# Forming the norms of non-target source rows in the edge stage instead of in layer 2 of a graph kernel

## The chip, the cores and the metric

The kernel runs on one core of a Trainium2 chip. The metric is the device time of one execution in microseconds. Before the change it is 2775.62 us, the median of three runs (2773.23 to 2778.85).

## What is computed

There are 100,000 nodes with 32 features each and 50,000 edges from `src` to `dst`, sorted by `dst`. Three rounds of averaging over incoming edges are followed by a norm; then two small networks run over every edge, their outputs are summed per node, a third network runs over the nodes, and a second norm follows.

```python
edge_index = jnp.stack([src, dst])
# _L0: three times x = segment_sum(x[src], dst) / max(count, 1); final = sum of x's / 4
x = _layernorm(x + _L0_gnn_ref(x, edge_index, 3), axis=-1)
# _L1, with x_past = x[src], x_future = x[dst]:
#   flow_fwd = relu(relu([x_future, x_past, attr] @ W1f + b1f) @ W2f + b2f), summed over dst
#   flow_bwd = relu(relu([x_past, x_future, attr] @ W1b + b1b) @ W2b + b2b), summed over src
#   result   = relu(relu([fwd_sum, bwd_sum] @ W1n + b1n) @ W2n + b2n)
x = _layernorm(x + _L1_gnn_ref(x, edge_index, edge_attr_16, ...), axis=-1)
```

A node that is the target of no edge has a mean of zero in every round, so its first norm is that of its own row of `x`, scaled.

## The kernel before

The edges are padded to NCH = 98 chunks of 512 (P = 128 partitions, U = 4 edges on each). Nodes lie in NBLK = 784 blocks of 128, in NG = 49 groups of 16 blocks; a group corresponds to two chunks. The engines' programs are written out by hand, each in order, and meet by semaphores (`wait_ge`, `hold`, `then_inc`).

`front()` holds the preparation and the three layers as one loop over n = 0 to 293, with k, c = divmod(n, NCH). GpSimd gathers rows by indirect DMA: in layer 1 (k = 0) four per chunk from `x` into a ring of 49 buffers (L411), in layers 2 and 3 two per chunk from `means` (L428), since only sources that are themselves targets ("active") have anything to fetch there. It runs up to GATHERS = 8 chunks ahead, and starts a layer only when all groups of the layer before are stored. VectorE spreads a chunk's rows over its windows (`products`, L706), TensorE multiplies by one-hot lanes that ScalarE builds (L892, L1038, L1043), and VectorE adds the banks into `node_sums` (`adds`, L724). SP stores each finished group to `means` and a block of zeros to `backward` (L964, L966). In layer 1 SP also keeps each chunk's gathered rows of `x` in DRAM, `rows0` (`keep`, L930).

In layer 2 the norm of sources that are no targets is formed beside this, one group of two chunks at a time: SP loads two chunks of `rows0` into `x_in` (L950), VectorE centres them (`centre0`, L771 and L773), ScalarE squares (L1059), VectorE sums (`spread0`, L778), ScalarE takes the root (L1063), VectorE inverts, multiplies by `inactive` (1 where the source is no target, else 0) and scales (`finish0`, L783, L785, L788), and SP stores the group to `y0_rows` (L970). In VectorE's program `centre0` and `finish0` stand between `products(n)` and `adds(n - 1)` of even chunks, `spread0` in the odd ones. In layer 3 the same engines form the norm of the nodes themselves (L738 to L757).

`edges_fast()` is the edge stage, a loop over the 98 chunks. For each chunk SP loads, in this order: the place row `at` (L1676), four windows of node rows `y_win` (L1681), `slot_at` (L1684), the stored norms of sources that are no targets into the middle columns of `feat` (L1687), the edge attributes (L1694), and the row of source ids (L1697). GpSimd gathers the norms of active sources (`y_src`, L1709) and adds the results to `backward` by four adding scatters (L1719); it takes chunk n's gathers and then chunk n - 4's scatters. VectorE's body for chunk c is: `split_rest` and `split_lo` of c - 1 with `unpack_hots` of c + 1 between them, `add_windows` of c - 2 with the one-hots of c, `src_rest` (L1769) of c + 1, `pick_blocks` (L1782) and `y_split_rest` (L1787) of c + 2, `src_lo` (L1774) of c + 1, `same_ids` (L1851) of c, `y_split_lo` (L1792) of c + 2, and `targets` (L1838 to L1846) of c - 1, which makes the list `put_src` that the scatters of c - 1 read. ScalarE converts between them, copies the transposed features (`feat_t`, L2017), applies the hidden layer (L2025), and copies the sums (`take_sums`, L1982) once the scatters of two chunks earlier have landed. TensorE transposes `feat`, puts the active sources into the transposed bank (L1948), picks the targets' rows (L1899), and runs the networks and the sums.

`nodes_out()` is the node stage: a loop over the 49 groups.

Of the kernel before, what the change touches and what calls it, by code (L numbers as in the profile page):

```python
# [5 lines left out]
ALU = mybir.AluOpType  # L6
ACT = mybir.ActivationFunctionType
# [7 lines left out]
P = 128  # L15
U = 4
# [72 lines left out]
def gnn(nc, x, src, dst, edge_attr, W1f, b1f, W2f, b2f, W1b, b1b, W2b, b2b, W1n, b1n, W2n, b2n, out):  # L89
# [62 lines left out]
    y0_rows = dram("y0_rows", [P, NCH, U * D], F32)  # L152
# [6 lines left out]
    with ExitStack() as ctx:  # L159
# [38 lines left out]
        flag = sb("flag", [1, 1], I32)  # L198

# [29 lines left out]
        def front():  # L229


            with ExitStack() as lctx:
# [64 lines left out]
                inactive = tmp("inactive", [P, TILES])  # L297
                eps0 = tmp("eps0", [P, 1])
# [10 lines left out]
                def fsem(name):  # L309
# [15 lines left out]
                (slot_ready, z0_ready, sq0_ready, var0_ready, rs0_ready, y0_ready, lch) = (fsem(n) for n in (  # L325
                    "slot_ready", "z0_ready", "sq0_ready", "var0_ready", "rs0_ready", "y0_ready", "source_chain"))
                kept = [fsem(f"kept{q}") for q in range(GATHERS)]
                r0_in, y0_stored = [fsem(f"r0_in{h}") for h in range(2)], [fsem(f"y0_stored{h}") for h in range(2)]
# [43 lines left out]
                with nc.Block() as block:  # L372
# [61 lines left out]
                    def _(dve):  # L434
# [314 lines left out]
                        def finish(g):  # L749
# [3 lines left out]
                            dve.wait_ge(inverted, NG + g + 1)  # L753
                            if g < 2:
                                dve.wait_ge(y0_stored[h], 16 * (NG // 2 + (h == 0)))
# [4 lines left out]
                        lchain = Chain(dve, lch, 2)  # L760
                        HB = GB // 2

                        def half_wide(t):
                            return t[:, 0:HB].unsqueeze(2).broadcast_to([P, HB, D])

                        def centre0(g):

                            h = g % 2
                            lchain.body(g)
                            dve.wait_ge(r0_in[h], 16 * (g // 2 + 1))  # L770
                            lchain.step(v.tensor_reduce(avg[:, 0:HB], x_in[h][:, 0:HB, :], AX, ALU.add))  # L771
                            hold(dve, y0_ready, g)
                            v.scalar_tensor_tensor(out=z[:, 0:HB, :], in0=half_wide(avg), scalar=-1.0 / D,  # L773
                                                   in1=x_in[h][:, 0:HB, :], op0=ALU.mult, op1=ALU.add).then_inc(z0_ready, 1)

                        def spread0(g):
                            dve.wait_ge(sq0_ready, g + 1)
                            v.tensor_reduce(var[:, 0:HB], sq[:, 0:HB, :], AX, ALU.add).then_inc(var0_ready, 1)  # L778

# [1549 lines left out]
```

## Time and profile before

| | |
|---|---|
| median of three runs | 2775.62 us |
| profiled execution | 2773.29 us |
| its span on the core | 2770.6 us |
| VectorE busy | 2068.3 us (75%) |
| GpSimd busy | 1815.5 us (66%) |
| TensorE busy | 1754.2 us (63%) |
| ScalarE busy | 1218.5 us (44%) |

The page of the profile divides the span into shares per engine. A stage has its own limit, so the timeline (instructions in order of time) and the waits (who waited for whom) are read stage by stage. In the rows, POOL is GpSimd, DVE is VectorE, ACT is ScalarE, PE is TensorE, and SPq is the queue of SP. "<-issue" marks idle time in which the profile shows nothing that was waited for.

### The profile page before, as it was taken

Reading aid. Unit: us, or ns where it says so; the run is one execution under the profiler, and the core shown is the slowest. Engines: PE = TensorE matmul, PEld = TensorE weight load, DVE = VectorE, ACT = ScalarE, POOL = GpSimd, SP = SyncE. Lnnn points to the kernel's source line nnn. Section 1 sums busy time; section 2 is a strip of 40 time slices with the busy share of each in tenths; the row PEclk is TensorE's granted clock in tenths of the full one; section 3 lists DMA queues with packets and bytes.
Section 4 is the critical chain, followed back from the end, with each engine's and each line's share of the span. In section 5 each row is a group of like instructions: output and inputs, shape, how many; then the busy total and the mean of one; then the engine's idle time right before and its main releaser. Section 6 shows DMA issues by size and latency. Waiting matters only on the chain. (4 is left out here: it accounts for less than half of the span.)

```text
span 2770.6 us, 60786 instructions
## 1 busy us (share of the span) xinstructions
PE 1754.2 (63%) x18555; PEld 1214.2 (44%) x18555; DVE 2068.3 (75%) x5735; ACT 1218.5 (44%) x2851; POOL 1815.5 (66%) x1491
## 2 busy tenths in 40 slices
PE   0333446644555545555468887888788777848886
PEld 0222335543333323222245555555555555536664
DVE  4988987744667768888877776777777777738887
ACT  0079149963444434444433333333333333316654
POOL 5977637776777155444258888888888888863332
PEclk9999997765556555555588888777888878869998
DMA  1034214443444344444456555555565555537775
GB/s 43 3 86 109 69 42 128 128 124 91 127 127 130 127 101 110 104 109 111 106 119 103 86 96 88 89 95 85 87 98 89 95 84 87 99 61 184 191 189 128
DMA packets 595154, 286.07 MB, mean 103 GB/s; under 512 B 402688, under 2 KB 519272, under 8 KB 595024
## 3 DMA queue, kind: packets, MB, share of 16 engines
q1 hardware_dynamic: 396172, 236.05, 31.8%
q0 software_dynamic: 87808, 22.57, 11.3%
q10 hardware_dynamic: 111044, 26.04, 4.8%
q8 instruction: 43, 0.70, 0.1%
q14 instruction: 87, 0.71, 0.1%
HBM read 174.55 MB, written 109.91 MB: 103 GB/s over the span
## 5 line engine op out<-in xcount | busy, mean ns | idle before, releaser
L892 PE MATMUL bank<-spread,lanes 128*128 128x128 f32 (+1 forms) x1568 | 542.9, 510 | 447.9 <-ACT lanes L1043 217.3
L1719 POOL DMA_INDIRECT backward<-h_sums,h_put_src x392 | 676.0, 1724 | 135.9 <-issue 104.8
L892 PEld LDWEIGHTS bank<-spread,lanes 128*128 128x128 f32 x1568 | 362.7, 291 | 627.4 <-ACT lanes L1043 516.1
L411 POOL DMA_INDIRECT ring<-in_x_dram,src_get x392 | 448.0, 1143 | 188.7 <-issue 164.2
L724 DVE TENSOR_TENSOR node_sums<-node_sums,bank 128x128 f32 (+1 forms) x784 | 276.6, 353 | 111.7 <-issue 19.6
L428 POOL DMA_INDIRECT late<-means,get_c x196 | 189.0, 964 | 242.8 <-DVE spread L706 125.3
L1709 POOL DMA_INDIRECT h_y_src<-y_rows,get_c x196 | 202.9, 1035 | 108.6 <-issue 108.2
L1955 PE MATMUL bank<-h_feat_t,w1e 128*128 128x512 f32 x196 | 143.9, 824 | 171.5 <-ACT h_feat_t L2017 171.5
L428 POOL DMA_INDIRECT ring<-means,get_c x196 | 197.2, 1006 | 72.6 <-issue 59.4
L1043 ACT ACTIVATE lanes<-off,one 128x256 f32<-128x256 f32 (+1 forms) x294 | 170.2, 579 | 76.6 <-PE bank L892 67.7
L1840 DVE SCALAR_TENSOR_TENSOR h_later<-h_sums,h_twice,h_away 128x4 f32<-128x4 f32 x98 | 21.9, 223 | 209.3 <-ACT h_sums L1982 208.8
L1948 PE MATMUL bank<-h_unpack,h_s_part 128*32 128x512 bf16 x588 | 177.1, 447 | 0.0
L1982 ACT COPY h_sums<-bank 128x132 f32<-128x132 f32 x98 | 26.3, 268 | 303.6 <-DMA backward<-h_sums,h_put_src 303.3
L1899 PEld LDWEIGHTS bank<-h_y_hi,h_pick 128*128 128x128 bf16 x1568 | 120.3, 97 | 77.4 <-issue 77.4
L1590 DVE TENSOR_SCALAR h_hot<-steps,hot_at 128x512 bf16<-128x512 f16 x392 | 151.5, 388 | 0.0
L1899 PE MATMUL bank<-h_y_hi,h_pick 128*128 128x32 bf16 x1568 | 130.2, 179 | 27.9 <-DVE h_y_lo L1792 26.3
L1599 PE MATMUL bank<-h_hi,h_hot 128*128 128x32 bf16 x1568 | 134.5, 183 | 15.6 <-DVE node_sums L1607 15.0
L2112 POOL COPY s_fb<-node_sums 128x512 f32 (+1 forms) x49 | 33.6, 686 | 168.4 <-PE bank L2139 159.8
L1913 PE MATMUL bank<-w2e,h_hid 128*128 128x64 f32 x784 | 132.2, 323 | 5.6 <-ACT h_hid L2025 5.6
L1599 PEld LDWEIGHTS bank<-h_hi,h_hot 128*128 128x128 bf16 x1568 | 125.5, 100 | 19.4 <-DVE node_sums L1607 16.3
L1599 PE MATMUL bank<-h_lo,h_hot 128*128 128x32 bf16 x1568 | 133.9, 183 | 0.0
L1599 PE MATMUL bank<-h_mid,h_hot 128*128 128x32 bf16 x1568 | 133.9, 183 | 0.0
(293 smaller groups left out, 5310.6 us busy)
## 6 DMA issues: line engine op xcount, KB each, us to landing
means<-node_sums SPq DMA_DIRECT2D x98, 256.0 KB, 2.2
backward<-zeros SPq DMA_DIRECT2D x98, 256.0 KB, 2.7
h_y_win<-y_lanes SPq DMA_DIRECT2D x392, 64.0 KB
h_rows<-src_padded SPq DMA_DIRECT2D x98, 256.0 KB
node_sums<-lane_dram SPq DMA_DIRECT2D x49, 256.0 KB
y_rows<-y_out SPq DMA_DIRECT2D x49, 256.0 KB, 2.2
y_lanes<-y_out SPq DMA_DIRECT2D x49, 256.0 KB, 3.0
h_at<-place_dram SPq DMA_DIRECT2D x98, 128.0 KB
```

The lines of the kernel that those rows point to most:

```text
L411: pool.indirect_dma_start(ring[n % RING][:, u, :], None, x, bass.IndirectOffsetOnAxis(get[SRC][:, n, u:u + 1].bitcast(U32), 0)).then_inc(g ...
L428: pool.indirect_dma_start(row[:, j, :], None, means[k - 1], bass.IndirectOffsetOnAxis(get_c[:, CW * c + j:CW * c + j + 1].bitcast(U32), 0) ...
L724: v.tensor_tensor(out=o, in0=o, in1=bank[n % 2][:, u * w * D:(u + 1) * w * D].rearrange("p (m d) -> p m d", m=w), op=ALU.add).then_inc(add ...
L892: ins = nc.tensor.matmul(bank[h][:, u * w:(u + 1) * w], lanes[h][:, u, :], spread[h][:, u * w:(u + 1) * w], start=True, stop=True)
L1043: nc.scalar.activation(lanes[h][:, 0:t, :], off[:, 0:t, :], ACT.Relu, bias=one[:, 0:1], scale=-1.0).then_inc(lanes_ready, 1)
L1590: return nc.vector.tensor_scalar(hot[:, u, :], steps[:, :], hot_at[:, bass.ds(c, 1), u:u + 1].squeeze(1), None, ALU.is_equal)
L1599: ins = nc.tensor.matmul(banks[u // 2][:, at:at + w], hot[:, u, m * P:(m + 1) * P], part[:, u, 0:w], start=(i == 0), stop=(i == len(parts) ...
L1709: pool.indirect_dma_start(y_src[n % AHEAD][:, j, :], None, means[2], bass.IndirectOffsetOnAxis(get_c[:, CW * n + j:CW * n + j + 1].bitcast ...
L1719: pool.indirect_dma_start(backward[u // 2], bass.IndirectOffsetOnAxis(ix_put[m % 2][:, u:u + 1].bitcast(U32), 0), sums[m % 2][:, u, 0:D], ...
L1899: ins = nc.tensor.matmul(y_bank[:, u * D:(u + 1) * D], pick[h][:, m, u * P:(u + 1) * P], part[:, u, m, :], start=(m == i == 0), stop=(m == ...
L1948: ins = nc.tensor.matmul(bank[h][3 * D:, :], part[:, a, :], unpack[h][:, a, :], start=(a == i == 0), stop=(a == CW - 1 and i == 2))
L1955: nc.tensor.matmul(hid_bank[:, :], w1e[:, :], feat_t[h][:, :], start=True, stop=True).then_inc(hid_mm, 1)
```

## The change

The norm of the sources that are no targets is no longer formed in layer 2. The table `y0_rows`, its stores, and the load, the wait and the norm's instructions in layer 2 are gone. In the edge stage SP loads chunk c of `rows0` into `r0` as the first of its loads, in place of the load of `y0_rows`; VectorE and ScalarE form the norm of chunk c + 1 in body c, and `finish0` writes the middle columns of `feat`. `inactive` and `eps0` become buffers that live through all stages, the norm has buffers of its own, and SP waits at the end of `front()` for the kept rows. The core of the diff:

```diff
-                            if k == 1 and c >= 2:
-                                if c % 2:
-                                    spread0((c - 3) // 2)
-                                else:
-                                    if c >= 4:
-                                        finish0((c - 4) // 2)
-                                    centre0((c - 2) // 2)
...
-                                if k == 1:
-                                    sp.wait_ge(y0_ready, g + 1)
-                                    sp.dma_start(y0_rows[:, 2 * g:2 * g + 2, :].rearrange("p c w -> p (c w)"),
-                                                 y_out[g % 2][:, 0:GB // 2, :].rearrange("p b d -> p (b d)")
-                                                 ).then_inc(y0_stored[g % 2], 16)
-                                    if g + 2 < NG:
-                                        load_r0(g + 2)
...
                         def body(c, h, j, q, r):
+                            hold(sp, z0_ready, c - 1, alone=True)
+                            sp.dma_start(r0[h][:, :, :], rows0[:, bass.ds(c, 1), :].rearrange(
+                                "p a (u d) -> p (a u) d", d=D)).then_inc(r0_in[h], 16)
                             hold(sp, pick_ready, c - 1, alone=True)
...
-                            sp.dma_start(feat[h][:, :, D:2 * D], y0_rows[:, bass.ds(c, 1), :].rearrange(
-                                "p a (u d) -> p (a u) d", d=D)).then_inc(y0_in[h], 16)
...
+                        def centre0(c, h, j):
+
+                            zchain.body(c)
+                            hold(dve, r0_in[h], 16 * (j + 1))
+                            zchain.step(v.tensor_reduce(avg0[:, :], r0[h][:, :, :], AX, ALU.add))
+                            v.scalar_tensor_tensor(out=z0[:, :, :], in0=over_row(avg0), scalar=-1.0 / D, in1=r0[h][:, :, :],
+                                                   op0=ALU.mult, op1=ALU.add).then_inc(z0_ready, 1)
+
+                        def spread0(c):
+                            hold(dve, sq0_ready, c + 1)
+                            v.tensor_reduce(var0[:, :], sq0[:, :, :], AX, ALU.add).then_inc(var0_ready, 1)
+
+                        def finish0(c, h):
+                            hold(dve, rs0_ready, c + 1)
+                            zchain.step(v.reciprocal(inv0[:, :], rs0[:, :]))
+                            zchain.step(v.tensor_tensor(out=inv0[:, :], in0=inv0[:, :], in1=inactive[:, bass.ds(c * U, U)],
+                                                        op=ALU.mult))
+                            hold(dve, turned, c - 1)
+                            v.tensor_tensor(out=feat[h][:, :, D:2 * D], in0=z0[:, :, :], in1=over_row(inv0),
+                                            op=ALU.mult).then_inc(y0_ready, 1)
...
                             if ahead:
-                                unpack_hots(c + 1, 1 - h, j + h)
+                                centre0(c + 1, 1 - h, j + h)
                             if lag:
                                 split_lo(c - 1, 1 - h)
+                            if ahead:
+                                unpack_hots(c + 1, 1 - h, j + h)
                             add_windows(c - 2, hot[h])
                             if ahead:
+                                spread0(c + 1)
                                 src_rest(c + 1, (q + 1) % AHEAD)
                             if ahead2:
                                 pick_blocks(c + 2, h, j + 1)
                                 y_split_rest(c + 2, h)
                             if ahead:
+                                finish0(c + 1, 1 - h)
                                 src_lo(c + 1)
...
-                            hold(pe, y0_in[h], 16 * (j + 1))
+                            hold(pe, y0_ready, c + 1)
...
                             if ahead:
+                                square0(c + 1)
                                 src_hi(c + 1, (q + 1) % AHEAD, r + (q + 1) // AHEAD)
                                 place(c + 1, 1 - h)
+                                root0(c + 1)
                             if ahead2:
                                 y_split_hi(c + 2, h, j + 1)
```

`square0` and `root0` are ScalarE's square of `z0` and its square root of `var0` (with the bias `eps0`), 128 and 4 elements per partition. Ahead of the loop the same steps stand for chunk 0.

## Rows read from the trace of the kernel before

**Rows 1.** Busy time by stretch, layer 1; columns: PE, PEld, DVE, ACT, POOL, clock, DMA, GB/s.

```profile
...
390.00:640.00 250.00, 154.47 (x764) 132.62 (x763) 162.24 (x474) 212.77 (x532) 191.96 (x191) 0.72 0.41 122
```

**Rows 2.** Timeline, end of layer 2, GpSimd and VectorE (start, length, idle before, releaser).

```profile
...
912.28 1.08 POOL L428 DMA_INDIRECT ring<-means,get_c  x1 [0.30 <-issue]
993.93 0.94 POOL L428 DMA_INDIRECT late<-means,get_c  x1 [80.58 <-DMA means<-node_sums]
...
980.39 0.68 DVE L706 TENSOR_TENSOR spread<-ring,into_c 128x512 f32<-128x512 f32 x1
```

**Rows 3.** Timeline, passage from layer 1 to layer 2.

```profile
...
642.69 0.94 POOL L411 DMA_INDIRECT ring<-in_x_dram,src_get  x1 [0.30 <-issue]
...
656.77 0.94 POOL L428 DMA_INDIRECT ring<-means,get_c  x1 [13.14 <-DMA means<-node_sums]
...
660.69 0.69 DVE L706 TENSOR_TENSOR spread<-ring,into_c 128x512 f32<-128x512 f32 x1 [8.39 <-DMA ring<-means,get_c]
...
661.49 2.04 PE L892 MATMUL bank<-spread,lanes 128*128 128x256 f32 x4 [10.91 <-issue]
```

**Rows 4.** Groups of VectorE by form: count, busy us, mean ns, idle us before, releaser.

```profile
...
L724 DVE TENSOR_TENSOR node_sums<-node_sums,bank 128x256 f32 x392 | 164.5, 420 | 54.8 <-issue 18.5 <-PE bank L892 1.2 <-DVE node_sums L724 0.5
...
L706 DVE TENSOR_TENSOR spread<-ring,into_c 128x512 f32<-128x512 f32 x98 | 67.9, 693 | 11.7 <-DMA ring<-means,get_c 11.5
...
L740 DVE TENSOR_REDUCE avg<-blend 128x16 f32<-128x512 f32 x49 | 33.6, 686 | 1.7
...
L773 DVE SCALAR_TENSOR_TENSOR z<-avg,x_in 128x256 f32<-128x256 f32 x49 | 20.8, 425 | 1.7
L771 DVE TENSOR_REDUCE avg<-x_in 128x8 f32<-128x256 f32 x49 | 20.6, 419 | 58.5 <-DMA x_in<-rows 58.5
```

**Rows 5.** Groups by form, 1600 to 2400 us (edge stage), GpSimd and VectorE.

```profile
...
L1719 POOL DMA_INDIRECT backward<-h_sums,h_put_src x295 | 513.9, 1742 | 89.9 <-issue 78.0 <-DVE h_put_src L1846 8.8 <-DMA backward<-h_sums,h_put_src 3.0
L1709 POOL DMA_INDIRECT h_y_src<-y_rows,get_c x148 | 152.9, 1033 | 45.1 <-issue 45.1
...
L1851 DVE TENSOR_TENSOR h_same<-h_rows,src_col 128x1024 bf16<-128x1024 int32 x74 | 89.9, 1214 | 0.0
...
L1787 DVE TENSOR_TENSOR h_y_rest<-h_y_win,h_y_hi 128x512 f32<-128x512 f32 x74 | 50.4, 682 | 0.6 <-ACT h_y_hi L1988 0.5
```

**Rows 6.** Line 1719 alone: shortest, median, longest in ns.

```profile
...
L1719 POOL DMA_INDIRECT backward<-h_sums,h_put_src x392: 1553/1620/4012, 1423.6 to 2466.9; - x196
```

**Rows 7.** Waits: VectorE from 1600 to 2400 us, then ScalarE over the span.

```profile
...
DVE h_later L1840 <- ACT h_sums L1982: 170.9, 67, 5.1
...
ACT h_sums L1982 <- DMA backward<-h_sums,h_put_src: 303.3, 91, 6.1
```

**Rows 8.** Timeline, middle of the edge stage, GpSimd and VectorE.

```profile
...
1907.96 2.10 POOL L1709 DMA_INDIRECT h_y_src<-y_rows,get_c  x1 [0.30 <-issue]
...
1922.72 1.62 POOL L1719 DMA_INDIRECT backward<-h_sums,h_put_src  x1 [0.30 <-issue]
...
1933.02 1.62 POOL L1719 DMA_INDIRECT backward<-h_sums,h_put_src  x1 [0.30 <-DVE h_put_src L1846]
...
1907.35 1.22 DVE L1851 TENSOR_TENSOR h_same<-h_rows,src_col 128x1024 bf16<-128x1024 int32 x1
...
1922.90 0.16 DVE L1845 TENSOR_TENSOR h_put<-h_later,src_put_row 128x4 f32<-128x4 f32 x1 [0.20 <-DVE h_later L1840]
1923.10 0.17 DVE L1846 TENSOR_SCALAR h_put_src<-h_put 128x4 int32<-128x4 f32 x1
```

**Rows 9.** Timeline, start of the edge stage, GpSimd and SP's issues.

```profile
...
1423.60 1.67 POOL L1719 DMA_INDIRECT backward<-h_sums,h_put_src  x1 [16.75 <-DVE h_put_src L1846]
...
1413.12 0.34 SPq L1697 DMA_DIRECT2D h_rows<-src_padded  x1
...
1421.94 0.34 SPq L1697 DMA_DIRECT2D h_rows<-src_padded  x1
```

**Rows 10.** Line 2180, square root of the node stage: ns, first and last start.

```profile
...
L2180 ACT ACT_TABLE_LOAD  x1: 1283/1283/1283, 2498.8 to 2498.8; - x1
```

## What the change is predicted to do

> **What bounds the kernel now.** The timeline gives the stages in order: layer 1 (of which the stretch from 390 to 640 us is steady [rows 1]), layer 2, layer 3, the edge stage, the node stage. Then I read, for the two that the change touches, what GpSimd, VectorE and ScalarE wait for, and ask which wait ends last.
>
> Layer 2: the first product is at 660.69 [rows 3], the last at 980.39 [rows 2], so a chunk takes 319.7 / 97 = 3.30 us, and the gathers for layer 3 start at 993.93 [rows 2]. GpSimd issues its two gathers a chunk freely: the last starts at 912.28 [rows 2], 1.31 us apart from 656.77 on [rows 3] (255.5 / 195). From there to 993.93 it waits 80.58 us [rows 2]. So GpSimd isn't the bound; VectorE and what it waits for is. The groups by form show what is in its way: per pair of chunks the norm of the source rows, whose first step, the reduce of L771, also waits 58.5 us in all for its rows [rows 4].
>
> Edge stage: per chunk GpSimd issues two gathers and four adding scatters, 1.033 and 1.742 us each with 0.30 us between two (45.1 us before 148 gathers, 89.9 before 295 scatters) [rows 5]: 2 x 1.33 + 4 x 2.05 = 10.8 us, the whole period of that stretch (800 us for 74 chunks). It is never without work: only at the start did it wait, 16.75 us [rows 9]. VectorE waits 170.9 us of these 800 for the sums that ScalarE copies [rows 7], 2.3 us a chunk, and ScalarE waits for the scatters to land (303.3 us over the stage [rows 7]). So VectorE needs about 10.8 - 2.3 = 8.5 us a chunk, and follows. The put list made at 1923.10 is for the scatters at 1933.02, not for those already running at 1922.72 [rows 8]: a reserve of about 9 us, so only the mean matters, not jitter.
>
> **The change part by part.**
>
> Layer 2 loses, per pair of chunks, four 256-wide passes of VectorE at 0.42 (two are in [rows 4]) and two short ones, some 2.0 us, and 58.5 / 49 = 1.2 us of waiting for rows [rows 4]; together 3.2 us of the pair's 6.6. ScalarE loses its square and root, SP a load, a store and a wait for the norm. What is late next? Without the norm VectorE has a product of 0.69 and two additions of 0.42 a chunk [rows 4], 1.5 us; TensorE 2.04 us for the four records of a chunk [rows 3]; both under GpSimd's 2 x 1.31 = 2.62. So the layer ends by its last gather. Layer 1 is the same loop without the norm, with the same two stores of 256 KB a pair, and its gathers too are 250 / 191 = 1.31 us apart [rows 1]: the stores don't slow GpSimd. From its last gather (642.69) to the next layer's first (656.77) are 14.1 us [rows 3]; a bound on the other side takes off the 2.1 us by which its last rows came late against a usual landing near 3 us: 12.0. So layer 3's gathers start at 912.28 + 12.0 to 14.1 = 924.3 to 926.4 instead of 993.93: a gain of 67.5 to 69.6 us. I take 68.6. Layer 3 itself has nothing of the norm; there the first square root now loads ScalarE's table (1.283 us, [rows 10] has the same load in the node stage), part of it behind waits: +0.5 (0 to 1.3).
>
> Edge stage, the steady part. VectorE gets per chunk a reduce, a centring, a reduce, a reciprocal, a 4-wide product and a 128-wide product. By the line through the 256- and 512-wide reduce (0.419 and 0.686 [rows 4]; 1.04 ns per element) a 128-wide pass is about 0.285 us; the small ones 0.16 each, as the 4-wide one at 1922.90 [rows 8]. Busy: 4 x 0.285 + 2 x 0.164 = 1.47 us. A chained step waits 0.04 us as before L1846, at most 0.20 where several computed values are waited for, as before L1845 [rows 8]; there are three chained steps and four other waits, most of them hidden under the instruction ahead. I take 0.2, so 1.7 us in all and 10.2 us a chunk, against GpSimd's 10.8. What is queued behind the new waits: ScalarE's root0 waits for spread0, which stands behind the window additions, some 2 us later than y_split_hi and the hidden layer ran until now; but their next users (y_split_rest after the four picks, the flow split in the next chunk) come later still, by about 0.2 and 2.7 us. TensorE's transposes now wait for finish0, which is directly ahead of src_lo, for which it waited anyway. SP's r0 load goes ahead of the place row and the four windows, 0.4 us each chunk, and leaves further down; the loop from same_ids over SP, the window load and y_split_rest back to same_ids grows by this 0.4 and finish0's 0.8, from 8.8 us at the start (1413.1 to 1421.9 [rows 9]) to 10.0, again below 10.8. The steady period therefore stays with GpSimd: +0.
>
> One thing can move GpSimd itself. The gather that starts at 1907.96, during the 1.22 us comparison of L1851, takes 2.10 us instead of about 1 [rows 8]; scatters are 1.553 us at least [rows 6], and 1.742 in the mean [rows 5]. Over the floor lie 4 x 0.19 + 2 x 0.09 = 0.9 us a chunk (means in [rows 5]; floors 1.553 [rows 6] and 0.94 [rows 2]). New VectorE operations with two operands in SBUF are the centring, the 4-wide and the last product, 0.74 us beside some 3.5 us of such operations now (1.21 for L1851, 0.68 for L1787 [rows 5] and for L1792, and smaller ones): 0.9 x 0.74 / 3.5 = +0.19 us a chunk. Against it, the reciprocal now stands between y_split_rest and the run src_lo, same_ids, y_split_lo; the run in which GpSimd can be held is cut. And the rows fetched come as 512 contiguous bytes per partition instead of four pieces of 128. I take 0, and -0.3 to +0.3 us a chunk (-29 to +29 us) into the range. The Trainium skill (SBUF — State Buffer, Who interferes with whom) says that a VectorE instruction with two SBUF inputs contends with a GpSimd instruction that reads SBUF, and that the port is locked, not shared. This speaks against the change; by it each overlap costs GpSimd the rest of the VectorE instruction, at worst the 73 us of the last rival below, and the long gather agrees [rows 8].
>
> Edge stage, the start. GpSimd can't scatter before the first put list (1423.60 [rows 9]), so there everything on VectorE's path counts: the prologue's root0 with a table load of 1.283 us stands ahead of src_hi (about +1.0 after overlap with a wait for the place row), two bodies with 1.7 us more each, of which about 0.8 lies under waits for loads, and SP's 0.4: +1.0 + 2.6 + 0.4 = +4.0 us (2 to 7).
>
> Node stage: its square root finds the table loaded; that load lay in the ramp at 2498.8 [rows 10]: -0.5 (0 to -1.3).
>
> **Sum** against the profiled execution's own 2773.29 us (span 2770.6, 2.7 us around it): -68.6 + 0.5 + 4.0 - 0.5 + 0 = -64.6, so 2708.7. That execution lies 2.3 us below the median of the three runs (2775.62), so I forecast **2711 us**. With the start's and the layer's own bounds and half of the scatter's it reaches from 2694 to 2731.
>
> **The rivals.**
>
> A, VectorE becomes the bound of the edge stage. For it: 10.2 of 10.8 us is close, and each of the seven waits at 0.20 [rows 8] would make it 8.5 + 1.47 + 1.4 = 11.4. Against it: most waits now cost 0.04. Halfway to that upper end the stage grows by 0.3 x 98 = 29 us: 2740.
>
> B, GpSimd is held less: the cut run frees a third of the 0.9 us a chunk above its floor: -0.3 x 98 = -29 us, 2682; two thirds of that would be 2690. For it: the longest holds need a run of two-operand operations. Against it: GpSimd meets the same 1.2 us comparison as before.
>
> C, the norm isn't what paces layer 2, and TensorE or the landing of rows takes over at 2.95 us a chunk, halfway from 3.30 to 2.62: half of the gain stays, 2744. Layer 1's pace [rows 1] speaks against it.
>
> D, slower: each of the new two-operand operations holds GpSimd for its whole length, 0.29 + 0.16 + 0.29 = 0.74 us a chunk, x 98 = 73 us, and the start's 4: 2711 + 73 = 2784. It decides from 65 / 98 = 0.66 us a chunk on. The gather of 2.10 us speaks for such a hold; against it, on average the present 3.5 us of such operations cost only 0.9.
>
> **How the numbers follow.** Forecast 0.60, A 0.16, B 0.11, C 0.06, D 0.07. The range holds the forecast, most of A and B, and C: **2688 to 2748**. About 0.2% (5.5 us) is what a measurement can tell from no change. D is the only case that ends slower; near its lower end it is within 0.2%: faster 0.92, same 0.03, slower 0.05.
>
> **What the profile after would show.** Layer 3's first gather at 924 to 927 us, GpSimd's wait before it 10 to 14 us, products of layer 2 some 2.6 us apart: else C. Scatters and gathers in the edge stage at 1.74 and 1.03 us in the mean (D: above 1.85; B: below 1.69), VectorE's wait for the sums at 0.3 to 1 us a chunk (A: gone, and GpSimd waiting for put lists). The first scatter, now at 1423.60 [rows 9], at 1423.6 - 68.6 + 0.5 + 4.0 = 1359.5. I'm wrong above all if GpSimd, saturated now, is idle in the edge stage.

## The result, and the profile after

The changed kernel takes **2667.86 us**, the median of four runs (2660.32 to 2668.7), against 2777.23 us before, over four runs on the same measure. The ratio is 0.9601, with a 95% interval of 0.9578 to 0.9623: 109 us less. The forecast of 2711 us had the sign and layer 2 right, but the gain is 1.7 times the forecast one, and the time lies 20 us below the range.

The page of the profile after, span and busy shares:

```profile
span 2657.7 us, 61378 instructions
...
PE 1749.1 (66%) x18555; PEld 1200.7 (45%) x18555; DVE 2108.9 (79%) x6029; ACT 1233.8 (46%) x2949; POOL 1775.6 (67%) x1491
```

In the span of 2657.7 us GpSimd has the same 1491 instructions as before in 1775.6 us instead of 1815.5: 40 us less, though nothing of its program changed. That is the first sign of what the forecast missed.

The timeline of GpSimd at the end of layer 2, the rows that answer to [rows 2]:

```profile
...
907.81 0.94 POOL L425 DMA_INDIRECT ring<-means,get_c  x1 [0.30 <-issue]
919.19 0.94 POOL L425 DMA_INDIRECT late<-means,get_c  x1 [10.44 <-DMA means<-node_sums]
```

Layer 3's first gather starts at 919.19 instead of 993.93, and GpSimd waits 10.44 us for it instead of 80.58. The gathers of layers 2 and 3, and then gathers and scatters of the edge stage (shortest, median, longest in ns; first and last start), after:

```profile
...
L425 POOL DMA_INDIRECT ring<-means,get_c x196: 940/944/1439, 653.8 to 907.8; - x196
L425 POOL DMA_INDIRECT late<-means,get_c x196: 938/942/1353, 919.2 to 1270.3; - x196
```

```profile
...
L1634 POOL DMA_INDIRECT h_y_src<-y_rows,get_c x196: 942/1019/1925, 1320.1 to 2323.4; - x196
...
L1644 POOL DMA_INDIRECT backward<-h_sums,h_put_src x392: 1553/1584/2323, 1351.8 to 2360.9; - x196
```

From first starts alone the span is divided into pieces:

| piece, from first start to first start | before | after | change | forecast |
|---|---|---|---|---|
| up to layer 2's first gather | 656.8 | 653.8 | -3.0 | 0 |
| layer 2 | 337.1 | 265.4 | -71.7 | -68.6 |
| layer 3 | 400.4 | 400.9 | +0.5 | +0.5 |
| start of the edge stage, to its first scatter | 29.3 | 31.7 | +2.4 | +4.0 |
| first to last scatter | 1043.3 | 1009.1 | -34.2 | 0 |
| after the last scatter | 303.7 | 296.8 | -6.9 | -0.5 |

The first and the last piece don't belong to the change: over the twelve kernels below they lie between 653.4 and 658.0, and between 294.8 and 304.7, with no relation to the edit. Two pieces carry the result, layer 2 and the scatters. The groups by form in the middle of the edge stage (count, busy us, mean ns, idle before), GpSimd after, to be held against [rows 5]:

```profile
...
L1644 POOL DMA_INDIRECT backward<-h_sums,h_put_src x308 | 497.7, 1616 | 93.9 <-issue 64.0 <-DVE h_put_src L1800 21.3 <-DMA backward<-h_sums,h_put_src 8.5
L1634 POOL DMA_INDIRECT h_y_src<-y_rows,get_c x152 | 164.5, 1082 | 46.3 <-issue 46.3
```

The mean scatter fell from 1742 to 1616 ns, the mean gather rose from 1033 to 1082; together 4 x 0.126 - 2 x 0.049 = 0.41 us less a chunk in these two windows. GpSimd's waits are the 0.30 us between two issues as before, so it is still the bound, and its own instructions became shorter. The norm's groups on VectorE in that stretch, and its wait for the sums:

```profile
...
L1712 DVE SCALAR_TENSOR_TENSOR h_z<-h_avg,h_r 128x128 f32<-128x128 f32 x77 | 22.4, 292 | 2.6
L1725 DVE TENSOR_TENSOR h_feat<-h_z,h_inv 128x128 f32<-128x128 f32 x76 | 22.2, 292 | 2.6
L1711 DVE TENSOR_REDUCE h_avg<-h_r 128x4 f32<-128x128 f32 x77 | 21.2, 275 | 0.0
L1717 DVE TENSOR_REDUCE h_var<-h_sq 128x4 f32<-128x128 f32 x77 | 20.7, 269 | 0.0
...
L1721 DVE RECIPROCAL h_inv<-h_rs 128x4 f32<-128x4 f32 x77 | 12.8, 166 | 0.0
L1722 DVE TENSOR_TENSOR h_inv<-h_inv,inactive 128x4 f32<-128x4 f32 x77 | 12.5, 163 | 11.0
```

```profile
...
DVE h_later L1794 <- ACT h_sums L1940: 41.2, 72, 1.9
```

The six add 1.46 us a chunk (0.275 + 0.292 + 0.269 + 0.166 + 0.163 + 0.292), and the wait for the sums shrank from 2.3 to 41.2 / 77 = 0.54 us a chunk ([rows 7] before).

### The profile page after: what moved, and what is told of

It reads as the page before. It is cut to its first block and busy times, and to the rows that moved or that the text cites. A ratio compares the mean times of both kernels' runs of the same rounds, so it can differ in the third digit from the quotient of the medians.

```text
span 2657.7 us, 61378 instructions
## 1 busy us (share of the span) xinstructions
PE 1749.1 (66%) x18555; PEld 1200.7 (45%) x18555; DVE 2108.9 (79%) x6029; ACT 1233.8 (46%) x2949; POOL 1775.6 (67%) x1491
## 5 line engine op out<-in xcount | busy, mean ns | idle before, releaser
L844 PE MATMUL bank<-spread,lanes 128*128 128x128 f32 (+1 forms) x1568 | 533.5, 501 | 384.1 <-ACT lanes L980 243.0
L1644 POOL DMA_INDIRECT backward<-h_sums,h_put_src x392 | 634.2, 1618 | 138.9 <-issue 87.2
L844 PEld LDWEIGHTS bank<-spread,lanes 128*128 128x128 f32 x1568 | 356.7, 287 | 560.3 <-ACT lanes L980 385.0
L1634 POOL DMA_INDIRECT h_y_src<-y_rows,get_c x196 | 209.9, 1071 | 108.2 <-issue 108.2
L1906 PE MATMUL bank<-h_unpack,h_s_part 128*32 128x512 bf16 x588 | 198.3, 490 | 0.0
L1913 PE MATMUL bank<-h_feat_t,w1e 128*128 128x512 f32 x196 | 122.1, 708 | 64.0 <-ACT h_feat_t L1984 63.6
L2083 POOL COPY s_fb<-node_sums 128x512 f32 (+1 forms) x49 | 34.2, 697 | 162.1 <-PE bank L2110 153.6
L1871 PEld LDWEIGHTS bank<-w2e,h_hid 128*128 128x128 f32 x784 | 111.6, 219 | 56.6 <-ACT h_hid L1994 55.5
L975 ACT ACTIVATE off<-lane_no,lane_c_at 128x128 f32<-128x128 f32 x392 | 135.0, 391 | 3.4
L703 DVE TENSOR_TENSOR spread<-ring,into_c 128x512 f32<-128x512 f32 x98 | 68.1, 694 | 83.0 <-DMA ring<-means,get_c 81.2
L1733 DVE TENSOR_SCALAR h_pick<-h_at,h_node_of 128x512 bf16<-128x512 f16 x392 | 131.2, 394 | 0.5 <-DMA h_at<-place_dram 0.5
```

The lines of the kernel that those rows point to most:

```text
L844: ins = nc.tensor.matmul(bank[h][:, u * w:(u + 1) * w], lanes[h][:, u, :], spread[h][:, u * w:(u + 1) * w], start=True, stop=True)
L1634: pool.indirect_dma_start(y_src[n % AHEAD][:, j, :], None, means[2], bass.IndirectOffsetOnAxis(get_c[:, CW * n + j:CW * n + j + 1].bitcast ...
L1644: pool.indirect_dma_start(backward[u // 2], bass.IndirectOffsetOnAxis(ix_put[m % 2][:, u:u + 1].bitcast(U32), 0), sums[m % 2][:, u, 0:D], ...
L1871: ins = nc.tensor.matmul(o, hid[h][:, u * P:(u + 1) * P], w2e[:, :], start=False, stop=(u == U - 1))
L1906: ins = nc.tensor.matmul(bank[h][3 * D:, :], part[:, a, :], unpack[h][:, a, :], start=(a == i == 0), stop=(a == CW - 1 and i == 2))
```

## Experiments

The question is why GpSimd's scatters take less time when VectorE does more. Three theories: SPACING (a fuller VectorE meets GpSimd's starts at other, better moments), CUT RUN (the reciprocal between `y_split_rest` and `src_lo` opens a gap in a run of two-operand instructions), PIECES (the rows come in pieces of 512 bytes instead of 128). All kernels keep the layer 2 of the changed kernel. For each the two rows of GpSimd from 1500 to 2300 us are shown; "the stretch" is the time from the first to the last scatter. "Measured" gives the ratio to the kernel before, run again beside each set, with its 95% interval. The ratio comes from four executions, the stretch from one of them: for l2_only that was the fastest of its four (2697.01 us, median 2707.15), so small differences between stretches say little. The kernels whose names begin with l2_ leave out the norm of the sources that are no targets.

**Layer 2 alone (l2_only).** The front of the changed kernel with the edge stage of before:

```diff
 # edge stage of before, and in it
-  sp.dma_start(feat[h][:, :, D:2 * D], y0_rows[:, bass.ds(c, 1), :]...
+  sp.dma_start(feat[h][:, :, D:2 * D], rows0[:, bass.ds(c, 1), :]...
```

> Layer 2 as in the changed kernel, edge stage as before; its load takes the raw kept rows, so the norm of non-target sources is left out. The forecast's term for layer 2 alone is -68.6 us; the two profiles so far show -71.8 from layer 2's first gather to layer 3's. Every theory expects layer 3's first gather at 919 to 926 us and a time near 2777 - 72 = 2705. From the first to the last scatter: 1043 us as before if the edge stage's own instructions made the remaining gain; about 1009 if it came from what layer 2 leaves behind.

```profile
...
L1639 POOL DMA_INDIRECT backward<-h_sums,h_put_src x297 | 508.9, 1713 | 90.5 <-issue 80.5 <-DVE h_put_src L1766 8.2 <-DMA backward<-h_sums,h_put_src 1.8
L1629 POOL DMA_INDIRECT h_y_src<-y_rows,get_c x150 | 156.2, 1042 | 45.7 <-issue 45.7
```

Measured: 0.9816 (0.9773 to 0.9859) of before; the stretch 1036.6 us, layer 2 268.2. So the front gives its part and the edge stage's own instructions the rest: on this measure the changed kernel's 0.9601 to 0.9623 lies 2% lower.

**VectorE filled with one-operand work (l2_fill).**

```diff
 # l2_only, and in VectorE's body
+  fill((0, 1), ())     # two 128-wide sums where centre0 stands
   split_lo(c - 1, 1 - h); unpack_hots(c + 1, 1 - h, j + h)
   add_windows(c - 2, hot[h])
+  fill((2,), ())       # one where spread0 stands
...
   y_split_rest(c + 2, h)
+  fill((3,), (0, 1))   # one and two reciprocals where finish0 stands
   src_lo(c + 1)
```

> The kernel l2_only (norm left out), with VectorE instructions of the changed kernel's lengths in the places of its norm, all with one operand: three to four 128-wide sums and two reciprocals a chunk, 1.5 us, and unpack_hots moved as in the change. No new loads, no ScalarE work. Theory SPACING (a fuller VectorE meets GpSimd at better moments, whatever the instructions are): first to last scatter 1009 to 1020 us, scatters 1.62 us in the mean. Theory CUT RUN (an instruction with one operand between y_split_rest and src_lo lets GpSimd in): about the same here, told apart by l2_gap. Theory PIECES (rows loaded as 512 bytes instead of 4 x 128): 1043 us, 1.73 us in the mean.

```profile
...
L1641 POOL DMA_INDIRECT backward<-h_sums,h_put_src x303 | 487.3, 1608 | 92.3 <-issue 69.5 <-DVE h_put_src L1768 19.8 <-DMA backward<-h_sums,h_put_src 3.0
L1631 POOL DMA_INDIRECT h_y_src<-y_rows,get_c x151 | 175.7, 1164 | 46.0 <-issue 46.0
```

Measured: 0.9701 (0.9658 to 0.9743); the stretch 1023.1 us, 13.5 less than l2_only, with the scatter's mean down to 1608 ns as in the changed kernel and the gather's up to 1164. More work on VectorE, none of it useful, made the kernel faster, by about half of what the changed kernel shows in this stretch. But the reciprocals also stand between `y_split_rest` and `src_lo`, so this kernel has the gap of the next one as well. The 1009 to 1020 us expected of SPACING were missed by 3 us.

**A gap alone (l2_gap).**

```diff
 # l2_only, and
   y_split_rest(c + 2, h)
+  v.reciprocal(invs[0][:, :], half[:, :])
   src_lo(c + 1)
```

> The kernel l2_only (norm left out), with one 4-wide reciprocal, 0.17 us, between y_split_rest and src_lo. CUT RUN: the scatters that took 4 us (from the start of y_split_rest to the end of same_ids) are gone, first to last scatter 1043 - 15 to -30. SPACING: 0.17 us change little, 1040 to 1045. PIECES: 1043 to 1045.

```profile
...
L1641 POOL DMA_INDIRECT backward<-h_sums,h_put_src x301 | 506.8, 1684 | 91.7 <-issue 79.5 <-DVE h_put_src L1768 10.7 <-DMA backward<-h_sums,h_put_src 1.5
L1631 POOL DMA_INDIRECT h_y_src<-y_rows,get_c x151 | 158.2, 1048 | 46.0 <-issue 46.0
```

The scatters alone, shortest, median and longest:

```profile
...
L1641 POOL DMA_INDIRECT backward<-h_sums,h_put_src x392: 1553/1620/2762, 1351.2 to 2377.8; - x196
```

Measured: 0.9729 (0.9688 to 0.977); the stretch 1026.6 us; the longest scatter is 2.76 us where before it was 4.01 ([rows 6]). The 4 us ones are gone, and the stretch lies in the 1013 to 1028 us that CUT RUN expected and outside the 1040 to 1045 of SPACING. Against l2_only it is 10 us shorter, and the median time 23 us (2683.78 against 2707.15). l2_fill lies only 3.5 us lower: what its filling does beyond the gap isn't shown by it.

**Rows in one piece (l2_wide_rows).**

```diff
 # l2_only, and
-  sp.dma_start(feat[h][:, :, D:2 * D], rows0[...]
+  sp.dma_start(r0[h][:, :, :], rows0[...]
```

> The kernel l2_only (norm left out), its rows loaded into a buffer of their own as 512 contiguous bytes a partition instead of into the middle columns of feat in four pieces of 128; the middle columns hold a constant. PIECES: first to last scatter 1009 to 1020 us. SPACING and CUT RUN: 1040 to 1045.

```profile
...
L1641 POOL DMA_INDIRECT backward<-h_sums,h_put_src x292 | 512.8, 1756 | 89.0 <-issue 79.5 <-DVE h_put_src L1770 7.6 <-DMA backward<-h_sums,h_put_src 1.8
L1631 POOL DMA_INDIRECT h_y_src<-y_rows,get_c x148 | 154.3, 1043 | 45.1 <-issue 45.1
```

Measured: 0.9782 (0.9731 to 0.9833), the stretch 1056.0 us, 19 more than l2_only, while the median times are alike (2703.25 and 2707.15). Nothing is gained, and PIECES falls. This run and l2_only also show that the stretch varies by some 10 us either way around the 1043.3 of before, where VectorE has slack.

**The changed kernel again (after_again), and with `finish0` moved (finish_first).**

```diff
                             if ahead2:
                                 pick_blocks(c + 2, h, j + 1)
-                                y_split_rest(c + 2, h)
                             if ahead:
                                 finish0(c + 1, 1 - h)
+                            if ahead2:
+                                y_split_rest(c + 2, h)
+                            if ahead:
                                 src_lo(c + 1)
```

> The changed kernel itself, on the chip of the next three, as their measure: near 0.960 of the kernel before, first to last scatter 1009 us (within 8).

> The changed kernel with finish0 ahead of y_split_rest instead of behind it: the same instructions, but y_split_rest runs straight into src_lo and same_ids again, all with two operands in SBUF. CUT RUN: some scatters of about 4 us are back, first to last scatter longer by 10 to 25 us. SPACING: unchanged within 5 us, since the total on VectorE is the same.

```profile
...
L1644 POOL DMA_INDIRECT backward<-h_sums,h_put_src x308 | 495.3, 1608 | 93.8 <-issue 58.8 <-DVE h_put_src L1800 22.5 <-DMA backward<-h_sums,h_put_src 12.5
L1634 POOL DMA_INDIRECT h_y_src<-y_rows,get_c x154 | 164.8, 1070 | 46.9 <-issue 46.9
```

```profile
...
L1644 POOL DMA_INDIRECT backward<-h_sums,h_put_src x308 | 488.7, 1587 | 93.9 <-issue 59.1 <-DVE h_put_src L1800 21.9 <-DMA backward<-h_sums,h_put_src 12.8
L1634 POOL DMA_INDIRECT h_y_src<-y_rows,get_c x155 | 171.3, 1105 | 47.2 <-issue 47.2
```

Measured: 0.9623 (0.9579 to 0.9668) and 0.9615 (0.9571 to 0.9659), the stretch 1007.9 and 1005.9 us. The run is whole again in finish_first, and nothing is lost: its longest scatter takes 2.44 us, where CUT RUN expected some of 4 us and 10 to 25 us more. So in the full change the cut isn't what helps. CUT RUN holds for l2_gap, where VectorE has slack, and isn't needed for the result: with the run uncut in both, the stretch of finish_first is 31 us shorter than that of l2_only.

Counted over all 392 scatters, before has 25 that take more than 2.5 us, 36 us over their shortest in all. l2_only has 19 (26 us), l2_gap 14 (16 us), and after, after_again and finish_first have none. What all gathers and scatters of the stretch take over their shortest otherwise is 49 us in before and 51 us in after. So these few long ones are what the changed kernel gained in this stretch.

What a hold (a GpSimd instruction kept waiting in its course by VectorE's) looks like is seen best side by side. The timeline of before, GpSimd and then VectorE:

```profile
...
1548.90 1.55 POOL L1719 DMA_INDIRECT backward<-h_sums,h_put_src  x1 [0.30 <-issue]
...
1742.46 3.99 POOL L1719 DMA_INDIRECT backward<-h_sums,h_put_src  x1 [0.30 <-issue]
...
1548.91 0.72 DVE L1787 TENSOR_TENSOR h_y_rest<-h_y_win,h_y_hi 128x512 f32<-128x512 f32 x1
...
1742.47 0.68 DVE L1787 TENSOR_TENSOR h_y_rest<-h_y_win,h_y_hi 128x512 f32<-128x512 f32 x1
1743.07 0.21 DVE L1774 TENSOR_TENSOR h_s_part<-h_s_rest,h_s_part 128x64 bf16<-128x64 f32 x1
1743.20 1.21 DVE L1851 TENSOR_TENSOR h_same<-h_rows,src_col 128x1024 bf16<-128x1024 int32 x1
1744.34 0.68 DVE L1792 TENSOR_TENSOR h_y_lo<-h_y_rest,h_y_mid 128x512 bf16<-128x512 f32 x1
```

The scatter at 1742.46, which starts with `y_split_rest` (L1787), takes 3.99 us instead of 1.56: four two-operand instructions follow each other until 1745.02, and the scatter ends 1.43 us after that. It is a close race: the scatter at 1548.90 also starts with `y_split_rest`, takes 1.55 us, and `y_split_rest` takes 0.72 us instead of 0.68. Of the 15 scatters of before that start within 0.03 us of it, seven take 3.98 to 4.01 us, two 2.10, and six 1.55 to 1.57. The same view of after_again:

```profile
...
1735.66 1.55 POOL L1644 DMA_INDIRECT backward<-h_sums,h_put_src  x1 [0.30 <-issue]
1737.52 1.58 POOL L1644 DMA_INDIRECT backward<-h_sums,h_put_src  x1 [0.30 <-issue]
1739.41 1.15 POOL L1634 DMA_INDIRECT h_y_src<-y_rows,get_c  x1 [0.30 <-issue]
...
1737.00 0.68 DVE L1738 TENSOR_TENSOR h_y_rest<-h_y_win,h_y_hi 128x512 f32<-128x512 f32 x1
...
1738.45 1.22 DVE L1805 TENSOR_TENSOR h_same<-h_rows,src_col 128x1024 bf16<-128x1024 int32 x1
1739.59 0.69 DVE L1743 TENSOR_TENSOR h_y_lo<-h_y_rest,h_y_mid 128x512 bf16<-128x512 f32 x1
```

The scatter at 1737.52 starts 0.5 us into `y_split_rest`, of which 0.16 us are left; the gather at 1739.41 starts 0.96 us into `same_ids`, 0.26 us before its end, and takes 1.15 instead of 0.95. The places repeat: the first gather of a chunk takes 1.13 to 1.16 us and the second 0.97 or 0.98 in the six chunks from 1500 us, from 1800 us and from 2100 us on alike, though the chunk after these last six has one of 1.74. Overlapping all GpSimd starts with VectorE's instructions (timeline rows from 1440 to 2440 us before, 1370 to 2330 in after_again) gives over the floors of 1.56 and 0.95 us: before 0.85 us a chunk, of which 0.65 in starts inside or just ahead of a two-operand instruction; after_again 0.48, of which 0.33.

**Two-operand fillers (l2_fill_two).**

```diff
 # l2_fill, with v.tensor_tensor of two buffers in place of
-  the second 128-wide sum, the second reciprocal, the last 128-wide sum
+  fill_two(0), a 4-wide product, fill_two(1)
```

> The kernel l2_fill (norm left out), with two of the 128-wide sums and one of the short instructions replaced by products of two operands in SBUF, in the places of the norm's centring, inversion mask and last product. Rival D of the prediction in its full form: 0.74 us a chunk more than l2_fill's 1023 us from first to last scatter, so 1095 us. Hold by chance only: +0.19 us a chunk or less, at most 1041. If GpSimd is held only when it starts inside such an instruction: 1015 to 1030.

```profile
...
L1642 POOL DMA_INDIRECT backward<-h_sums,h_put_src x300 | 490.1, 1634 | 91.4 <-issue 71.3 <-DVE h_put_src L1769 18.0 <-DMA backward<-h_sums,h_put_src 2.1
L1632 POOL DMA_INDIRECT h_y_src<-y_rows,get_c x149 | 174.2, 1169 | 45.4 <-issue 45.4
```

Measured: 0.9678 (0.9632 to 0.9724), the stretch 1032.5 us, 9.4 more than l2_fill: +0.1 us a chunk for 0.74 us of two-operand work. Rival D, in which each holds GpSimd for its whole length, falls: it asked for +72. The 1032.5 us fit a hold by chance (at most 1041) and miss the 1015 to 1030 of the third expectation by 2.5.

**`same_ids` by one-operand instructions (same_scalar).**

```diff
-  v.tensor_tensor(out=same[h]..., in0=rows[h]..., in1=get_col(SRC, c)..., op=ALU.is_equal)
+  for u in range(U):
+      v.tensor_scalar(same[h][:, u, :], rows[h][:, (u // 2) * 2 * P:(u // 2 + 1) * 2 * P],
+                      col_f[:, bass.ds(c, 1), u:u + 1].squeeze(1), None, ALU.is_equal)
```

> The changed kernel with same_ids, one instruction of 1.2 us with two operands, as four with one operand each and the id as a number per partition, which take about as long together. If the hold by two operands is the cause of GpSimd's long gathers and scatters, the part that starts inside same_ids (0.22 us a chunk in the changed kernel) goes: first to last scatter 1009 - 20 = 989 us. If the length of VectorE's work is what counts, or the loads that SP issues then: 1009.

```profile
...
L1645 POOL DMA_INDIRECT backward<-h_sums,h_put_src x298 | 491.6, 1650 | 90.9 <-issue 77.8 <-DVE h_put_src L1802 8.2 <-DMA backward<-h_sums,h_put_src 4.9
L1635 POOL DMA_INDIRECT h_y_src<-y_rows,get_c x149 | 173.8, 1166 | 45.4 <-issue 45.4
```

Measured: 0.9716 (0.9667 to 0.9764), the stretch 1034.8 us: 27 us longer than after_again, where 20 less were expected. The timeline shows where the expectation went, GpSimd and VectorE:

```profile
...
1732.38 1.63 POOL L1635 DMA_INDIRECT h_y_src<-y_rows,get_c  x1 [0.30 <-issue]
...
1731.38 1.14 DVE L1807 TENSOR_SCALAR h_same<-h_rows,h_col_f 128x256 bf16<-128x256 int32 x4
1732.43 0.69 DVE L1745 TENSOR_TENSOR h_y_lo<-h_y_rest,h_y_mid 128x512 bf16<-128x512 f32 x1
```

The gather isn't held by the four one-operand instructions. But it starts 0.05 us ahead of `y_split_lo`, and is held for the whole 0.69 us of that (1.63 us instead of 0.95). The hold by one instruction was removed and the next took its place: 39 gathers of this stretch are held by 0.69 us, 27 us in all.

**No long two-operand instruction (no_two).**

```diff
 # same_scalar, and
-  v.tensor_tensor(out=y_rest..., in0=y_win[h]..., in1=y_hi..., op=ALU.subtract)
+  v.tensor_scalar(y_rest..., y_win[h]..., 0.0, None, ALU.mult)
-  v.tensor_tensor(out=y_lo..., in0=y_rest..., in1=y_mid..., op=ALU.subtract)
+  v.tensor_scalar(y_lo..., y_rest..., 0.0, None, ALU.mult)
```

> The changed kernel with same_ids as four instructions of one operand, and y_split_rest and y_split_lo as products with the constant zero (one operand), which leaves out the middle and low parts of the targets' rows. HOLD (GpSimd is held only where it starts inside an instruction with two operands in SBUF): of 0.48 us a chunk over the floors of 1.56 and 0.95 us, the 0.3 that start inside y_split_rest, same_ids or y_split_lo go, and first to last scatter is 1008 - 30 = 978 us. If something else that happens at that time holds GpSimd (SP's issues, VectorE being busy at all): 1000 us or more.

```profile
...
L1645 POOL DMA_INDIRECT backward<-h_sums,h_put_src x311 | 496.2, 1596 | 94.8 <-issue 63.7 <-DVE h_put_src L1802 22.6 <-DMA backward<-h_sums,h_put_src 8.5
L1635 POOL DMA_INDIRECT h_y_src<-y_rows,get_c x154 | 163.2, 1060 | 46.9 <-issue 46.9
```

```profile
...
1722.16 1.31 POOL L1635 DMA_INDIRECT h_y_src<-y_rows,get_c  x1 [0.30 <-issue]
...
1722.16 0.41 DVE L1745 TENSOR_SCALAR h_y_lo<-h_y_rest 128x512 bf16<-128x512 f32 x1
```

Measured: 0.9613 (0.9584 to 0.9643), the stretch 997.4 us, the shortest of all, but only a third of the way from after_again to the 978 expected. The pair of timeline rows shows a part of the reason: the new `y_split_lo` has one operand, takes 0.41 us for 512 elements instead of 0.68, and a gather that starts with it is still held by 0.36 us. So a fast one-operand instruction holds GpSimd too. 31 gathers are held by more than 0.3 us, 0.13 us a chunk, of the 0.2 us a chunk by which the stretch misses the 978; the rest isn't traced.

**Shifting the run (late_028, late_056, early_052).** LOCKSTEP says that GpSimd's starts keep fixed places against VectorE's run, so that moving the run changes the holds by itself. One or two more 128-wide sums ahead of `pick_blocks`; and `unpack_hots` behind `y_split_lo` instead of ahead of the window additions.

```diff
+  v.tensor_reduce(late_by[0][:, :], before[:, 0, :].rearrange("p (u d) -> p u d", d=D), AX, ALU.add)
   pick_blocks(c + 2, h, j + 1)
```

> The changed kernel with one more 128-wide sum, one operand, 0.28 us, ahead of pick_blocks, so that y_split_rest, same_ids and y_split_lo lie 0.28 us later against GpSimd. LOCKSTEP (what counts is where GpSimd's starts fall in the run, and that is the same in nearly every chunk): the first gather now starts 0.2 us before the end of same_ids and is held 0.2; here it is held some 0.5: first to last scatter 1008 + 20 to + 45. A mere total of VectorE's work, with GpSimd saturated: 1008 within 5.

```profile
...
L1645 POOL DMA_INDIRECT backward<-h_sums,h_put_src x304 | 487.9, 1605 | 92.7 <-issue 69.5 <-DVE h_put_src L1801 13.7 <-DMA backward<-h_sums,h_put_src 9.4
L1635 POOL DMA_INDIRECT h_y_src<-y_rows,get_c x152 | 175.8, 1157 | 46.3 <-issue 46.3
```

> As late_028 with two such sums, 0.56 us. VectorE then needs 9.9 + 0.56 = 10.4 us a chunk and becomes the bound too. LOCKSTEP: 1008 + 45 to + 75. A mere total: VectorE waits no more, 1008 to 1015.

```profile
...
L1645 POOL DMA_INDIRECT backward<-h_sums,h_put_src x297 | 488.6, 1645 | 90.5 <-issue 71.0 <-DVE h_put_src L1801 12.2 <-DMA backward<-h_sums,h_put_src 7.3
L1635 POOL DMA_INDIRECT h_y_src<-y_rows,get_c x150 | 176.3, 1175 | 45.7 <-issue 45.7
```

> The changed kernel with unpack_hots (two instructions, one operand, 0.52 us) moved from ahead of the window additions to behind y_split_lo, so that the run of two-operand instructions lies 0.52 us earlier against GpSimd, with the same work in all. LOCKSTEP: the first gather then starts behind same_ids, inside y_split_lo, and a scatter comes near feat and same_ids; the time moves by more than 10 us, which way depends on that scatter: 990 or 1025. A mere total: 1008 within 5.

```profile
...
L1644 POOL DMA_INDIRECT backward<-h_sums,h_put_src x306 | 497.5, 1626 | 93.3 <-issue 62.5 <-DVE h_put_src L1800 19.8 <-DMA backward<-h_sums,h_put_src 11.0
L1634 POOL DMA_INDIRECT h_y_src<-y_rows,get_c x154 | 162.2, 1053 | 46.9 <-issue 46.9
```

Measured: 0.9685 (0.9659 to 0.9711), 0.9751 (0.9728 to 0.9773) and 0.9636 (0.9609 to 0.9664); the stretch 1021.8, 1037.1 and 1012.4 us. Moving the run later costs 14 us and 29 us, less than the 20 to 45 and 45 to 75 of LOCKSTEP but more than a mere total allows: in late_028 VectorE still waits for the sums, 42.0 us in this window against 39.0, and GpSimd's gathers went from 1070 to 1157 ns all the same. In late_056 it waits for them too (41.0 us), so VectorE didn't become the bound there, though that was expected. Moving it earlier changed 4 us, as a mere total expects (5) and where LOCKSTEP wanted more than 10: what the gathers won (1053 ns) the scatters lost (1626).

All fourteen profiles on one line. The mean scatter and gather give the time over the floors per chunk, 4 x (scatter - 1.553) + 2 x (gather - 0.940):

| kernel | over the floors, us a chunk | stretch, us |
|---|---|---|
| no_two | 0.41 | 997.4 |
| finish_first | 0.47 | 1005.9 |
| after_again | 0.48 | 1007.9 |
| early_052 | 0.52 | 1012.4 |
| after | 0.54 | 1009.1 |
| late_028 | 0.64 | 1021.8 |
| l2_fill | 0.67 | 1023.1 |
| l2_gap | 0.74 | 1026.6 |
| l2_fill_two | 0.78 | 1032.5 |
| l2_only | 0.84 | 1036.6 |
| same_scalar | 0.84 | 1034.8 |
| late_056 | 0.84 | 1037.1 |
| before | 0.95 | 1043.3 |
| l2_wide_rows | 1.02 | 1056.0 |

A straight line, 965 + 86 times the middle column, meets every stretch within 4 us, and 965 / 97 = 9.95 is the floor of GpSimd's six instructions and their gaps (4 x 1.553 + 2 x 0.94 + 6 x 0.30 = 9.9). With the time over the floors taken over the whole stretch instead of a window, the line is 958 + 97 times it, and meets every stretch within 1 us; 97 is the number of chunks. GpSimd is the bound in every one of them, and what differs is only how long its own instructions are.

## Why the prediction was right or wrong

**Layer 2: right in mechanism, 3 us too small.** The gain was 71.7 us, where I took 68.6 and bounded it by 67.5 to 69.6. GpSimd's last gather became the bound and is free-running at (907.8 - 653.8) / 195 = 1.30 us apart. The passage to layer 3's first gather took 11.4 us (907.81 to 919.19), where I had bounded it by 12.0 to 14.1 from the passage of layer 1 ([rows 3]). Over the kernels with this front layer 2 takes 263.6 to 268.2 us, a gain of 69 to 74. Rival C is out: layer 2's gathers never waited, and its products are 2.6 us apart.

**Layer 3 and the edge stage's start: right.** +0.5 us as taken; +2.4 us, inside the 2 to 7, below the 4.0 taken. ScalarE's tables are loaded where I expected it, at 941.9 us in layer 3 and at 1326.1 ahead of the edge stage's loop, and no more in the node stage.

**VectorE's new load: right.** Forecast 1.47 us busy, measured 1.46; forecast 10.2 us a chunk in need, measured 10.4 - 0.54 = 9.9. VectorE didn't become the bound (rival A), and GpSimd stayed saturated, as the forecast said.

**GpSimd's own instructions: the step that failed.** "The steady period therefore stays with GpSimd: +0", and then "I take 0, and -0.3 to +0.3 us a chunk". Measured: 10.76 to 10.40 us a chunk, -0.35 us, x 97 = -34 us, outside even the bound. What went are the scatters over 2.5 us: 25 of them, together 36 us over the shortest, became none. Two things were wrong in its working. I priced the holds by the share of two-operand work, as if starts fell at random; by that more such work could only cost. But what counts is where the starts fall, and that moves when VectorE's program changes: against l2_only, l2_fill gained 13.5 us and l2_gap 10 with work of no use. A hold can also go through the instruction behind: the gather at 1907.96 [rows 8] starts 0.61 us before the end of the comparison and takes 1.16 us more than its shortest, to the end of the `y_split_lo` that follows. And I put the gain, rival B, to the cut of the run, at a chance of 0.11; its size (0.3 us a chunk, 2682 us) was nearly right, its reason was not that of the result. The cut does help a kernel with slack on VectorE (l2_gap, 17 us under before), but finish_first restores the run at no cost. That the size came close is luck. So the range ended at 2688 where the case that came true had been priced at 2682: it should have reached down to it.

**What stays open.** That the changed kernel gains 15 us more in the stretch than l2_fill (1008 against 1023) isn't taken apart. Its work has waits on ScalarE between the pieces and other lengths; the gathers are 1070 ns against 1164, so its first gather starts nearer the end of a hold. Which wait puts it there wasn't tried. Nor is it shown whether the added length of VectorE's program or its changed order moved the starts: no kernel adds work to l2_only without that gap and with the order left as it was. Nor does a single number give the place of the starts in advance: two of the three shifts missed their expected size, and the third had none. The 7 us after the last scatter and the 3 us before layer 2 are the spread of profiles.

## What to carry to other kernels

Where GpSimd's indirect DMAs are the bound and their mean duration lies over their shortest, the difference is a term of the sum of its own: look in the timeline at what VectorE runs at the start of the long ones. Such a term can't be priced by VectorE's total; it changes with shifts between the two engines, by 14 and 29 us here for one and two idle sums. So an edit that lengthens VectorE's program needs a range for this term on both sides: here the stretch came out between 46 us below and 13 us above that of before, and the whole term was 92 us (0.95 x 97). And moving work out of a stage whose bound it is into one where its engine has slack is sound if the slack is read from the last wait: 2.3 us a chunk took 1.5 of work at no loss.

## What the runs showed of the hardware

An indirect DMA instruction of GpSimd that starts while VectorE runs an instruction with two operands in SBUF is prolonged by about what is left of that instruction: 0.69 us when it starts 0.05 us ahead of the 0.69 us `y_split_lo` (same_scalar), 0.2 when 0.26 are left of `same_ids` (after_again). With a run of such instructions behind each other it is up to 2.46 us (4.012 against 1.553, before), though GpSimd can also get in between two of them (two scatters of 2.10 us in before). One that is already under way isn't prolonged: the 1.55 us scatter at 1735.66 runs through the start of `y_split_rest` at 1737.00 and takes its floor. Under way begins a little after the start that the profile shows, as the gather of same_scalar started 0.05 us ahead of `y_split_lo` and was held. Where both start together either can win, and then `y_split_rest` takes 0.72 us instead of 0.68. This agrees with the Trainium skill (SBUF — State Buffer, Who interferes with whom), by which the port is locked and two SBUF inputs contend with a GpSimd instruction that reads SBUF. It also agrees that a fast mode with one input holds it: the 0.41 us product of no_two held a gather by 0.36. What I hadn't expected is that such holds can shrink by adding VectorE work, and that six instructions a chunk can settle into nearly the same places chunk after chunk.
